# Graph layer with top-2 experts on one core: expert weights laid out along a trail of pairs, a plain scatter, rows added by VectorE

## The chip, the cores and the metric

The kernel runs on one core of a Trainium2 chip. The metric is the device time of one execution in microseconds (us), lower is better. The engines are TensorE (PE in the profile; its weight loads are listed apart as PEld), VectorE (DVE), ScalarE (ACT), GpSimd (POOL) and SyncE (SP). Each has its own sequencer, which takes the instructions of its engine one by one; what PE's sequencer does itself is listed as PEldq.

## The reference

```python
def gnn(x, w1, w2, w3, b1, b2, b3, edge_row, edge_col, edge_val):      # on layernorm(x)
    support, trans = x @ w1, x @ w2 + b2
    gate = sigmoid(x @ w3 + b3)
    agg = segment_sum(support[edge_col] * edge_val[:, None], edge_row, num_segments=n)
    return trans + gate * (relu(agg + b1) - trans)

def ffn(x, Wg, W, V, W2):                                              # on layernorm(x)
    topv, topi = top_k(x @ Wg, 2)
    gw = sum(softmax(topv)[..., None] * one_hot(topi, 8), -2)
    for e in range(8):
        y = y + gw[..., e:e+1] * ((silu(x @ W[e]) * (x @ V[e])) @ W2[e])

x = x + gnn(layernorm(x), ...)
x = x + ffn(layernorm(x), ...)
```

x is 10000 x 512 in float32, there are 5000 edges and 8 experts of 64 hidden columns (W[e], V[e]: 512 x 64, W2[e]: 64 x 512). Each row uses two experts.

## The kernel before

Three stages follow each other. Rows come in 79 tiles of 128 (TILES).

**Edges and first products.** For each tile PE forms x @ w3 and x @ w2, and 40 edge tiles are gathered, multiplied by w1 and added into `agg` by GpSimd. Matrices are split into a high and a low part (`_hi`, `_lo`), and a product is the sum of hi x hi, hi x lo and lo x hi.

**Mixing and sorting.** A tile's x1 = x + gnn is stored to `out`. Its gate logits give the best two experts. The unordered pair is one of 28 classes. Groups of four tiles (20 groups) go through `classes(g)`, which finds the pair, which of the two is first, and the shares; GpSimd scatters each row's number, 1/std and two shares to a slot of its class (`slots`). Then a short chain works out how many pages of 128 rows each class needs, and fills three tables: `pair_i` (the two experts of a page), `row_of` (its row numbers) and `tables` (1/std and shares). The weights W and V of all experts have by then been put in `wV_parts`, with [chunk, expert, hi/lo, 128] in a partition.

**Pages.** There are 106 pages (PAGES), each with rows of one class, so each with one pair of experts. GpSimd gathers the rows of a page from `out` into a ring of 10 buffers (`load_page`) and, for a page that is done, adds its result to the rows of `out` by a scatter whose DMA adds (`compute_op=ALU.add`). PE's program is written out, with this in turn s: `page_transpose(s + 2)` (four transposes), `hidden_products(s + 1)` (16 products: for each of two experts and four chunks, the high part against 256 columns [hi | lo] and the low part against 128 columns), `pair_of(s + 2)` (the expert numbers read from `pair_i` into registers of the sequencer, one `value_load` each), `h_transpose(s)` (two transposes) and `experts_out(s - 1)` (four products over 512 columns). ACT copies the high part of the page (`page_high`), copies the hi x lo half of the hidden sums (`hidden_low`), takes a sigmoid, copies hT and copies the result (`experts_copy`). DVE makes `pageT_lo`, adds the halves (`hidden_sum`), forms silu and h, and hT_lo. Semaphores order all of it; each engine works off its list in the written order.

The calls of the page stage on PE:

```python
for s in range(PAGES):
    page_transpose(s + 2)
    if s + 1 < PAGES:
        hidden_products(s + 1, pairs[s + 1])
        if s + 2 < PAGES:
            pairs[s + 2] = pair_of(s + 2)
    h_transpose(s)
    if s > 0:
        experts_out(s - 1, pairs.pop(s - 1))
```

## Time and profile before

| | |
|---|---|
| runs | 1226.11, 1227.21, 1228.67 us; median 1227.21 |
| profiled execution | 1226.42 us, its span (first to last instruction) 1224.7 us |
| busy, whole span | PE 90%, PE weight loads 78%, DVE 74%, POOL 74%, ACT 50% |
| page stage | first page read by GpSimd at 847 us, last weight load of PE at about 1217 us: 30% of the span |
| transfers | 220 MB, mean 180 GB/s |

A page of the profile lists busy times and shares, 40 slices of the span, the chain of work that ended last, and the costliest groups of instructions. Views of the trace list instructions in order of time, by line, or by source line with the first and last start. Busy PE is not PE at its peak, since matmuls overlap in the records: the distance between starts tells the pace.

### The profile page before, as it was taken

The numbers are of one execution on the slowest core, as the hardware profiler recorded it, in microseconds if no ns is written. First come the engines' busy times: TensorE is split into PE (matmuls) and PEld (weight loads), VectorE is DVE, ScalarE is ACT, GpSimd is POOL, SyncE is SP. The second block draws the span as 40 slices with busy tenths as digits, with TensorE's granted clock in tenths as the row PEclk, the third lists the DMA queues.
The fourth block names the chain that finished last, engine by engine and source line by source line (L and its number), as shares of the span: only waits on it lengthen the run. The fifth ranks groups of instructions, "written<-read, shape, count | busy, mean of one in ns | idle before, by whom it ended". The sixth has DMA issues, their size and how long they took to land. (4 is left out here: it accounts for less than half of the span.)

```text
span 1224.7 us, 23541 instructions
## 1 busy us (share of the span) xinstructions
PE 1105.8 (90%) x6486; PEld 952.0 (78%) x6486; DVE 904.4 (74%) x2165; ACT 616.2 (50%) x1503; POOL 901.6 (74%) x1007
## 2 busy tenths in 40 slices
PE   4898989999999799999998999862999999999997
PEld 2687868777778587777777877751999999999996
DVE  6567578888886588878978787851777777777775
ACT  3333334333333275666565656550566666666664
POOL 2867277767775567979898898885587878788875
PEclk9899989999999899989899999965999999999999
DMA  8999866766776786776667676612577778787620
GB/s 299 338 392 360 286 152 152 178 162 154 161 176 120 227 283 189 240 214 199 202 201 218 218 217 197 215 61 54 97 136 136 134 137 139 139 141 137 101 29 2
DMA packets 115323, 220.27 MB, mean 180 GB/s; under 512 B 21322, under 2 KB 26442, under 8 KB 115200
## 3 DMA queue, kind: packets, MB, share of 16 engines
q1 hardware_dynamic: 79520, 155.95, 39.3%
q0 software_dynamic: 35680, 62.81, 29.0%
q8 instruction: 61, 1.00, 0.3%
q14 instruction: 62, 0.51, 0.1%
HBM read 129.79 MB, written 103.05 MB: 190 GB/s over the span
## 5 line engine op out<-in xcount | busy, mean ns | idle before, releaser
L1389 PE MATMUL bank<-w_hi,xT_hi 128*128 128x512 f32 x624 | 258.1, 414 | 24.4 <-DVE gate_in L1040 19.7
L1389 PE MATMUL bank<-w_hi,xT_lo 128*128 128x512 f32 x624 | 248.6, 398 | 0.0
L1389 PE MATMUL bank<-w_lo,xT_hi 128*128 128x512 f32 x624 | 247.8, 397 | 0.0
L1548 PE MATMUL bank<-wV_parts,pageT_hi 128*128 x848 | 210.9, 339 | 1.8 <-DVE pageT_lo L969 1.8
L753 POOL DMA_INDIRECT out_rows<-page_out,row_of x106 | 169.0, 1594 | 55.4 <-issue 38.2
L1550 PE MATMUL bank<-wV_parts,pageT_lo 128*128 x848 | 189.2, 223 | 0.0
L1550 PEld LDWEIGHTS bank<-wV_parts,pageT_lo 128*128 128x128 f32 x848 | 163.5, 193 | 0.0
L1548 PEld LDWEIGHTS bank<-wV_parts,pageT_hi 128*128 128x128 f32 x848 | 160.7, 190 | 2.3 <-issue 2.2
L1389 PEld LDWEIGHTS bank<-w_hi,xT_hi 128*128 128x128 f32 x624 | 120.4, 193 | 50.8 <-DVE gate_in L1040 23.2
L741 POOL DMA_INDIRECT page_x<-out_rows,row_of x106 | 118.5, 1118 | 40.8 <-issue 30.3
L1389 PEld LDWEIGHTS bank<-w_hi,xT_lo 128*128 128x128 f32 x624 | 120.0, 192 | 27.1
L1389 PEld LDWEIGHTS bank<-w_lo,xT_hi 128*128 128x128 f32 x624 | 120.8, 194 | 23.1
L604 POOL DMA_INDIRECT agg<-messages_out,target x40 | 65.1, 1627 | 88.8 <-DVE target L1148 52.4
L705 POOL DMA_INDIRECT slots<-meta,slot_i x79 | 85.6, 1084 | 23.3 <-issue 20.0
L798 ACT ACTIVATE base_gate<-gate_in 128x512 f32<-128x512 f32 x79 | 49.7, 629 | 101.8 <-DVE gate_in L1040 101.7
L1349 DVE TENSOR_TENSOR z<-bank,z_low 128x256 f32<-128x256 f32 x106 | 45.0, 425 | 75.4 <-ACT z_low L929 75.3
L969 DVE TENSOR_TENSOR xT_lo<-xT_in,xT_hi 128x512 fp32r<-128x512 f32 x79 | 66.4, 840 | 45.1 <-ACT xT_hi L783 44.5
L558 POOL TENSOR_TENSOR a_rs<-a_ve,minus_half 128x1 f32<-128x1 f32 x79 | 51.6, 653 | 63.3 <-ACT a_ve L789 48.8
L1566 PE MATMUL bank<-wO_hi,hT 128*128 x212 | 92.6, 437 | 0.1
L1471 PEld LDWEIGHTS bank<-wg_c,x1T 128*128 128x128 f32 x632 | 78.5, 198 | 15.9 <-ACT x1T L874 13.9
L861 ACT ACTIVATE deviations<-x 128x512 f32<-128x512 f32 x79 | 49.8, 630 | 71.1 <-POOL x L672 67.8
L1471 PE MATMUL bank<-wg_c,x1T 128*128 128x8 f32 x632 | 78.1, 258 | 7.0 <-ACT x1T L874 6.8
(189 smaller groups left out, 2826.9 us busy)
## 6 DMA issues: line engine op xcount, KB each, us to landing
agg<-b_all SPq DMA_DIRECT2D x20, 1024.0 KB, 6.7
xT_in<-in_xT SPq DMA_DIRECT2D x79, 256.0 KB, 4.0
x_in<-in_x SPq DMA_DIRECT2D x79, 256.0 KB, 3.3
agg_in<-agg SPq DMA_DIRECT2D x79, 256.0 KB, 4.4
out_rows<-x SPq DMA_DIRECT2D x79, 256.0 KB, 5.1
lead_rows<-base_gate SPq DMA_DIRECT2D x35, 512.0 KB, 4.3
lead_in<-lead_rows SPq DMA_DIRECT2D x35, 512.0 KB, 5.6
slots<-page_meta SPq DMA_DIRECT2D x1, 4480.0 KB, 26.6
```

The source lines that it names most:

```text
L558: nc.gpsimd.tensor_tensor(a_rs[t % 2][:, :], a_ve[t % 2][:, :], minus_half[:, 0:1], ALU.pow).then_inc(a_rstd, 1)
L604: pool.indirect_dma_start(out=agg, out_offset=bass.IndirectOffsetOnAxis(ap=target[:, k:k + 1], axis=0), in_=edge_msg[k % EDGE_SLOTS], in_o ...
L705: pool.indirect_dma_start(out=slots, out_offset=bass.IndirectOffsetOnAxis(ap=slot_i[:, q, j:j + 1], axis=0), in_=meta[:, q, j, :], in_offs ...
L741: pool.indirect_dma_start(out=page_x[s % PAGE_RING][:, :], out_offset=None, in_=out, in_offset=bass.IndirectOffsetOnAxis(ap=row_of[:, s:s ...
L753: pool.indirect_dma_start(out=out, out_offset=bass.IndirectOffsetOnAxis(ap=row_of[:, s:s + 1], axis=0), in_=page_out[s % 3][:, :], in_offs ...
L861: nc.scalar.activation(deviations[:, :], x1[b % X1_RING][:, :], ACT.Copy, accum_out=b_sum[:, b % 2:b % 2 + 1]).then_inc(b_summed, 1)
L969: nc.vector.tensor_tensor(out, whole, f32(high), ALU.subtract).then_inc(done, 1)
L1389: last = nc.tensor.matmul(ps, a[:, c, :], b[:, c, :], start=n == 0, stop=n == len(terms) - 1)
L1471: last = nc.tensor.matmul(p_lg[:, j * NE:(j + 1) * NE], x1T[b % 2][:, c, :], wg_c[:, c, :], start=c == 0, stop=c == C - 1)
L1548: nc.tensor.matmul(out_hi_lo, hi[:, c, :], weights[:, bass.ds(pair[e] * 2 * P, 2 * P)], start=c == 0, stop=False)
L1550: done = nc.tensor.matmul(out_hi_lo[:, 0:P], lo[:, c, :], weights[:, bass.ds(pair[e] * 2 * P, P)], start=False, stop=c == C - 1)
L1566: done = nc.tensor.matmul(p_y[s % 2][:, :], hT[s % 2][:, e, :], wOp[b][:, bass.ds(pair[e], 1), :].rearrange("p a d -> p (a d)"), start=n = ...
```

## The change

The experts' weights get a new layout, `wV_trail`: 32 entries in an order TRAIL in which each of the 28 pairs stands once as two neighbours. Entry k holds [chunk, hi/lo, 128] of expert TRAIL[k]. The first 8 entries are experts 0 to 7 and are written as before; the other 24 are copies, 17 made by ACT and 7 by DVE, between the mixing stage and the pages. So the two experts of a page can be read as one operand of 2 x 128 columns, and a page's hidden sums come from 12 products of 256 columns (hi x hi, hi x lo, lo x hi per chunk), summed in PSUM. `pair_i` gets a third row, the place of the pair on the trail, and `pair_of` reads three numbers a page. The two halves need no adding, so `hidden_low`, `hidden_sum` and the DVE product for silu go; ACT uses its Silu on the sums in PSUM. DVE adds a page's rows to its result (`page_sum`, in place of ACT's copy), and the scatter writes without adding. A page's rows must therefore stay until its result is formed: the ring has 7 buffers, loaded 6 ahead, and `load_page` waits for `out_rdy` instead of `pageT_ps`. Since a pair may stand on the trail with its higher expert first, `classes(g)` has two more DVE instructions per group (`near`, and `lo_first` compared with it), and GpSimd sets one more column per class (`class_at`, 28 memsets). Two memsets of page buffers wait behind the copies.

```diff
+TRAIL = (0, 1, 2, 3, 4, 5, 6, 7, 0, 4, 7, 2, 5, 0, 3, 6, 1, 4, 6, 0, 2, 4, 1, 3, 5, 7, 1, 5, 2, 6, 3, 7)
+HALFWAY = 4
+ON_SCALAR = 17
-        wVt = sb("wV_parts", [P, C, NE, 2, P], F32R)
+        wVt = sb("wV_trail", [P, ENTRIES, C, 2, P], F32R, trail)
...
             def load_page(s):
-                    after(pool, pageT_ps, s - PAGE_RING + 1)
+                    after(pool, out_rdy, s - PAGE_RING + 1)
...
                     in_=page_out[s % 3][:, :], in_offset=None, bounds_check=ROWS - 1, oob_is_err=False,
-                    compute_op=ALU.add,
...
+            act_e.wait_ge(x1_rdy, TILES)
+            wait_parts(act_e, WVB)
+            for at in range(NE, NE + ON_SCALAR):
+                nc.scalar.activation(wVt[:, at, :, :, :], wVt[:, TRAIL[at], :, :, :], ACT.Copy).then_inc(trail_laid, 1)
...
+            def gate_of_hidden(s):
                 if s < PAGES:
                     act_e.wait_ge(z_ps, s + 1)
+                    after(act_e, h_rdy, 2 * (s - 1))
+                    nc.scalar.activation(silu[s % 2][:, :, :], by_expert(s)[:, :, 0:FE], ACT.Silu,
+                                         scale=tables[:, 1, s:s + 1]).then_inc(silu_rdy, 1)
...
+                nc.vector.scalar_tensor_tensor(near[:, 0:n], higher[:, 0:n], -(HALFWAY + 0.5), lower[:, 0:n],
+                                               ALU.add, ALU.is_lt).then_inc(code_rdy, 1)
...
+                nc.vector.tensor_tensor(lo_first[:, 0:n], lo_first[:, 0:n], near[:, 0:n],
+                                        ALU.is_equal).then_inc(lo_first_rdy, 1)
...
+            for at in range(NE + ON_SCALAR, ENTRIES):
+                nc.vector.tensor_copy(wVt[:, at, :, :, :], wVt[:, TRAIL[at], :, :, :]).then_inc(trail_laid, 1)
...
+            def page_sum(s):
+                after(dve, out_st[s % 3], 16 * (s // 3))
+                dve.wait_ge(y_ps, s + 1)
+                nc.vector.tensor_tensor(page_out[s % 3][:, :], p_y[s % 2][:, :], page_x[s % PAGE_RING][:, :],
+                                        ALU.add).then_inc(out_rdy, 1)
...
             def pair_of(s):
-                return [pe.value_load(pair_i[0:1, s, e:e + 1], min_val=0, max_val=NE - 1) for e in range(2)]
+                return [pe.value_load(pair_i[0:1, e, s:s + 1], min_val=0, max_val=last) for e, last in
+                        enumerate((NE - 1, NE - 1, ENTRIES - 2))]
...
-                for e in range(2):
-                    out_hi_lo = p_z[s % 2][:, e * 2 * P:(e + 1) * 2 * P]
-                    for c in range(C):
-                        weights = wVt[:, c, :, :, :].rearrange("p e a n -> p (e a n)")
-                        nc.tensor.matmul(out_hi_lo, hi[:, c, :], weights[:, bass.ds(pair[e] * 2 * P, 2 * P)],
-                                         start=c == 0, stop=False)
-                        done = nc.tensor.matmul(out_hi_lo[:, 0:P], lo[:, c, :], weights[:, bass.ds(pair[e] * 2 * P, P)],
-                                                start=False, stop=c == C - 1)
+                for c in range(C):
+                    for n, (rows, b) in enumerate(((hi, 0), (hi, 1), (lo, 0))):
+                        done = nc.tensor.matmul(by_expert(s), rows[:, c, :], wVt[:, bass.ds(pair[2], 2), c, b, :],
+                                                start=c + n == 0, stop=c + n == C + 1)
```

PE's program before, from the last two products of one page's hidden sums to the transposes of h. `ISA` is an instruction of the sequencer: ahead of a product it works out an address, behind TENSOR_LOAD it checks the value.

```order
L1548 ISA
L1548 MATMUL bank<-wV_parts,pageT_hi 128x256
L1550 MATMUL bank<-wV_parts,pageT_lo 128x128
L1537 TENSOR_LOAD pair_i
L1537 ISA x2
L1537 TENSOR_LOAD pair_i
L1537 ISA x2
L1558 MATMUL bank<-ident,h 128x128 [waits hT_lo,h_rdy]
L1558 MATMUL bank<-ident,h 128x128
```

The same place of the changed kernel:

```order
L1579 ISA
L1579 MATMUL bank<-wV_trail,pageT_hi 128x256
L1579 ISA
L1579 MATMUL bank<-wV_trail,pageT_hi 128x256
L1579 MATMUL bank<-wV_trail,pageT_lo 128x256
L1569 TENSOR_LOAD pair_i
L1569 ISA x2
L1569 TENSOR_LOAD pair_i
L1569 ISA x2
L1569 TENSOR_LOAD pair_i
L1569 ISA x2
L1587 MATMUL bank<-ident,h 128x128 [waits hT_lo,h_rdy]
```

A chunk has now three products on two address instructions, where it had four (two experts) on two; so the address instructions stay eight a page, the products go from 16 to 12, and one TENSOR_LOAD with its two checks is added.

DVE's program of one page before (`bank3` holds the hidden sums, `bank4` hT):

```order
L969 TENSOR_TENSOR pageT0_lo<-bank0,pageT0_hi 128x512 [waits pageT_hi]
L1349 TENSOR_TENSOR z1<-bank3,z_low1 128x256 [waits h_rdy,z_low_rdy]
L969 TENSOR_TENSOR hT0<-bank4,hT0 64x256 [waits hT_hi]
L1357 SCALAR_TENSOR_TENSOR silu1<-z1,rs_squared,sig1 128x128 [waits sig_rdy]
L1362 SCALAR_TENSOR_TENSOR h1<-z1,tables,silu1 128x128 [waits silu_rdy,hT_ps]
```

And of the changed kernel, up to the next page's `pageT_lo`:

```order
L1384 SCALAR_TENSOR_TENSOR h0<-bank2,share_rs,silu0 128x128 [waits hT_ps,silu_rdy]
L1384 SCALAR_TENSOR_TENSOR h0<-bank2,share_rs,silu0 128x128
L986 TENSOR_TENSOR hT1<-bank5,hT1 64x256 [waits hT_hi]
L1399 TENSOR_TENSOR page_out1<-bank6,page_x2 128x512 [waits y_ps,out_st1]
L986 TENSOR_TENSOR pageT0_lo<-bank0,pageT0_hi 128x512 [waits pageT_hi]
```

Two instructions left the page (z, silu), and `page_out` over 512 columns came in, behind hT.

## Rows read from the trace of the kernel before

**Rows 1.** Stretches: length, busy of PE, PEld, DVE, ACT, POOL, granted clock, DMA, GB/s.

```profile
500.00:600.00 100.00, 91.14 (x476) 75.87 (x477) 85.54 (x197) 60.20 (x163) 85.34 (x93) 0.91 0.72 214
1000.00:1050.00 50.00, 50.00 (x384) 46.60 (x383) 37.02 (x90) 32.03 (x75) 40.08 (x30) 1.00 0.77 136
```

**Rows 2.** Timeline of the weight loads of one page: start, length, engine, line.

```profile
1000.76 0.59 PEld L1394 LDWEIGHTS bank<-ident,page_x 128*128 128x128 f32 x4
1001.31 0.19 PEld L1548 LDWEIGHTS bank<-wV_parts,pageT_hi 128*128 128x128 f32 x1
1001.42 0.19 PEld L1550 LDWEIGHTS bank<-wV_parts,pageT_lo 128*128 128x128 f32 x1
...
1003.17 0.20 PEld L1558 LDWEIGHTS bank<-ident,h 128*128 128x128 f32 x2
1003.34 0.19 PEld L1566 LDWEIGHTS bank<-wO_hi,hT 128*128 128x128 f32 x1
...
1004.15 0.59 PEld L1394 LDWEIGHTS bank<-ident,page_x 128*128 128x128 f32 x4
```

**Rows 3.** Sequencer, 852.5 to 858.7 us: ns min/median/max, first and last start.

```profile
L1537 PEldq TENSOR_LOAD <-pair_i x4: 301/310/489, 852.0 to 854.2; - x4
...
L1548 PEldq FUSED_REGOPS  x16: 46/46/65, 854.8 to 858.5; - x16
...
L1548 PE MATMUL bank<-wV_parts,pageT_hi x8: 522/522/577, 855.0 to 858.0; 128*128 x8
```

**Rows 4.** The same within one page: loads to 1004.6 and to 1004.7 us, address instructions.

```profile
L1537 PEldq TENSOR_LOAD <-pair_i x2: 298/300/303, 1001.3 to 1001.9; - x2
...
L1537 PEldq TENSOR_LOAD <-pair_i x3: 298/303/306, 1001.3 to 1004.6; - x3
...
L1548 PEldq FUSED_REGOPS  x8: 46/46/60, 1003.5 to 1004.5; - x8
...
L1566 PEldq FUSED_REGOPS  x2: 51/51/51, 1002.8 to 1003.1; - x2
```

**Rows 5.** The loads over 862.5 to 905 us, and over 862.5 to 1207 us.

```profile
L1537 PEldq TENSOR_LOAD <-pair_i x26: 298/302/306, 862.7 to 903.5; - x26
...
L1537 PEldq TENSOR_LOAD <-pair_i x204: 298/303/345, 862.7 to 1205.5; - x102
```

**Rows 6.** The chain that ended last, in order of time, at the second page.

```profile
863.80 0.22 issue
```

**Rows 7.** GpSimd by line, 900 to 1000 us: busy us, mean ns, idle before and releaser.

```profile
L753 POOL DMA_INDIRECT out_rows<-page_out,row_of x30 | 47.9, 1596 | 11.9 <-issue 11.9
L741 POOL DMA_INDIRECT page_x<-out_rows,row_of x30 | 33.1, 1103 | 9.2 <-issue 8.9 <-ACT page_out L948 0.3
```

**Rows 8.** VectorE by line, 900 to 1000 us.

```profile
L969 DVE TENSOR_TENSOR pageT_lo<-bank,pageT_hi 128x512 fp32r<-128x512 f32 x30 | 20.8, 692 | 0.9
L1362 DVE SCALAR_TENSOR_TENSOR h<-z,tables,silu 128x128 f32<-128x128 f32 x60 | 18.6, 350 | 3.1
L969 DVE TENSOR_TENSOR hT<-bank,hT 64x256 fp32r<-64x256 f32 x29 | 12.4, 428 | 0.9
```

**Rows 9.** Timeline between the mixing stage and the pages.

```profile
823.86 0.19 ACT L892 ACTIVATE meta<-half_gap 128x3 f32<-128x3 f32 x1
...
832.45 0.51 DVE L1333 CAST pair_i<-bank 1x106 int32<-1x106 f32 x2
...
844.83 0.66 PEld L1526 LDWEIGHTS bank<-ident,page_meta 106*128 106x128 f32 x4 [12.91 <-DMA page_meta<-slots,page_i]
```

**Rows 10.** Single lines, ns min/median/max: ACT copies, class memsets, a small DVE instruction.

```profile
L772 ACT ACTIVATE wO_hi<-stage x2: 1892/1900/1909, 543.9 to 562.1; 128x2048 fp32r<-128x2048 f32 x2
...
L777 ACT ACTIVATE w_hi<-stage x8: 630/630/633, 11.3 to 23.8; 128x512 fp32r<-128x512 f32 x8
...
L618 POOL MEMSET class_lo<- x28: 112/113/114, 32.0 to 34.3; 128x1 f32 x28
...
L1244 DVE SCALAR_TENSOR_TENSOR code<-lower,higher x20: 146/158/196, 457.0 to 822.2; 128x4 f32<-128x4 f32 x19, 128x3 f32<-128x3 f32 x1
```

More of the change, by code:

```diff
@@ L47, in gnn_experts_kernel @@
     NCLS = len(CLASSES)
+    PAIRS = [(a, b) if b - a <= HALFWAY else (b, a) for a, b in CLASSES]
+    PAIR_AT = [list(zip(TRAIL, TRAIL[1:])).index(pair) for pair in PAIRS]
+    ENTRIES = len(TRAIL)
+    assert TRAIL[:NE] == tuple(range(NE)) and HALFWAY == NE // 2
     PAGES = (ROWS + NCLS * (P - 1)) // P
@@ L118, in gnn_experts_kernel @@
         ids = sb("ids", [P, TILES])
-        b2_all = sb("b2_all", [P, D])
-        b3_all = sb("b3_all", [P, D])
+        biases = ExitStack()
+        b2_all = sb("b2_all", [P, D], F32, biases)
+        b3_all = sb("b3_all", [P, D], F32, biases)
+        biases.close()
+        hT = [sb(f"hT{i}", [P, 2, P], F32R) for i in range(2)]
+        silu = [sb(f"silu{i}", [P, 2, FE]) for i in range(2)]
+        share_rs = sb("share_rs", [P, 2, P])
         wg_raw = sb("wg_raw", [P, C, NE])
@@ L170, in gnn_experts_kernel @@
         edge_stage.close()
-        wVt = sb("wV_parts", [P, C, NE, 2, P], F32R)
         wOp = parts("wO", [P, NE, D])
+        trail = ExitStack()
+        wVt = sb("wV_trail", [P, ENTRIES, C, 2, P], F32R, trail)
+        trail.close()
+        first_entries = sb("first_entries", [P, NE, C, 2, P], F32R)
         dense = ExitStack()
-        stage = [sb(f"stage{i}", [P, C, D], F32, dense) for i in range(2)]
         w2p = parts("w2", [P, C, D], dense)
@@ L195, in gnn_experts_kernel @@
         x1T = [sb(f"x1T{i}", [P, C, P], F32, dense) for i in range(2)]
+        staged = ExitStack()
+        stage = [sb(f"stage{i}", [P, C, D], F32, staged) for i in range(2)]
+        staged.close()
+        blank = ExitStack()
+        page_meta = sb("page_meta", [P, BLANK], F32, blank)
+        class_n = sb("class_n", [NCLS, 1], F32, blank)
+        class_full = sb("class_full", [NCLS, CAP_PAGES], F32, blank)
+        class_pages = sb("class_pages", [NCLS, 1], F32, blank)
+        class_first = sb("class_first", [NCLS, 1], F32, blank)
@@ new lines, in gnn_experts_kernel @@
+        class_end = sb("class_end", [NCLS, 1], F32, blank)
+        class_shift = sb("class_shift", [NCLS, 1], F32, blank)
+        begun = sb("begun", [NCLS, PAGES], F32, blank)
+        in_class = sb("in_class", [NCLS, PAGES], F32, blank)
+        page_row = sb("page_row", [NCLS, PAGES], F32, blank)
+        page_i = sb("page_i", [PAGES, 1], I32, blank)
+        blank.close()
+        early = ExitStack()
+        page_out = [sb(f"page_out{i}", [P, D], F32, early) for i in range(3)]
+        page_x = [sb(f"page_x{i}", [P, D], F32, early) for i in range(EARLY_PAGES)]
@@ L747, in _ @@
             pool.wait_ge(row_rdy, 1)
-            for s in range(PAGE_RING - 2):
+            pool.wait_ge(blank_rdy, 4 + PAGE_RING)
+            for s in range(PAGE_RING - 1):
                 load_page(s)
             for s in range(PAGES):
-                load_page(s + PAGE_RING - 2)
+                load_page(s + PAGE_RING - 1)
                 pool.wait_ge(out_rdy, s + 1)
@@ L1096, in _ @@
             dve.wait_ge(setup_ps, 1)
-            for i in range(2):
+            for i in range(3):
                 nc.vector.tensor_copy(class_cols[:, i + 1:i + 2],
@@ L1304, in _ @@
                                      float(NOWHERE)).then_inc(blank_rdy, 1)
-            for p in range(EARLY_PAGES, PAGE_RING):
-                nc.vector.memset(page_x[p][:, :], 0.0).then_inc(blank_rdy, 1)
             dve.wait_ge(class_ps, 1)
@@ L1379, in _ @@
                 page_low(s + 2)
-                hidden_sum(s + 1)
+                hidden(s + 1)
                 hT_low(s)
-                hidden(s + 1)
+                if s > 0:
+                    page_sum(s - 1)
+            page_sum(PAGES - 1)
         @block.tensor
```

146 lines of the change are left out of this document (59 added, 87 removed).

## The prediction, made before the changed kernel ran

> **What bounds the kernel now.** Three views of the page stage, in this order. First the stretches: over 1000 to 1050 us PE is busy all 50 us at full clock, POOL 40, DVE 37, ACT 32 [rows 1]. So the array of TensorE sets the pace. Next the weight loads of one page in order of time [rows 2]; the reader is to look at the distance of starts, not at the lengths. From 1000.76 to 1004.15 us is one page: 3.39 us. The four page transposes take 0.55 us, the hidden products 1.86 us (1001.31 to 1003.17), the two transposes of h 0.17, the four products of `experts_out` 0.81. Within the hidden products the starts are 0.115 us apart, whether the product has 256 columns (L1548) or 128 (L1550): the pace there is that of the weight loads, not of the columns.
>
> The third view is what PE's sequencer does itself, and it is easily passed over, since it counts as busy time of nobody. It reads the experts' numbers of each page with `value_load`, two a page, each some 303 ns by its record [rows 3]. But the record is not the price. In the start of the page stage, with the array waiting, the four loads start between 852.0 and 854.2 us and the first address instruction behind them at 854.8 [rows 3]: four loads with their checks fill 2.8 us, the first of them cold. In the steady state two loads of one page start at 1001.3 and the next page's first at 1004.6 [rows 4]; over 862.7 to 903.5 us there are 26 loads [rows 5]. The two loads of that page start at 1001.3 and 1001.9, 0.6 us apart to the tenth [rows 4]; the four at the start give 2.8 / 4 = 0.70 with a cold one among them (a record of 0.49 us instead of 0.30). I take 0.65 us for a load with its two checks. So a page costs the sequencer 1.3 us of loads, in which it hands nothing to the array; the array lives on what was queued before.
>
> How long is the sequencer's whole page? After the start it is behind (the array stood still 0.22 us for want of instructions at 863.80 [rows 6]) and then catches up, so there it runs at its own speed. 26 loads are 13 pages, and the last start is a second load: (903.5 - 0.65 - 862.7) / 12 = 3.35 us a page. Over the whole loop it is (1205.5 - 0.65 - 862.7) / 101 = 3.39 us, the array's pace [rows 5]. **So PE has two clocks that are nearly equal: array 3.39 us a page, sequencer 3.35.** The first is the bound by 0.04 us only.
>
> **The change on PE, in the page loop.** Array: 16 hidden products become 12, each with its weight load. A product of 512 columns takes 0.81 / 3.5, about 0.23 us, so 256 columns take 0.115 and fit under a load's 0.115; that the sum goes over two experts' 128 columns apart I cost at nothing. 4 x 0.115 = 0.46 us less: array 3.39 - 0.46 = 2.93 us a page. Sequencer: eight address instructions a page before and after, the same waits, but a third `value_load`: plus 0.65 us. Products and weight loads cost it next to nothing: the eight address instructions of the hidden products, with two products behind each, start 1.0 / 7 = 0.14 us apart, and the two of `experts_out` 0.3 us apart with one more between them, so 0.15 with one product each [rows 4]. Four fewer products give back between 0 and 0.1 us. Its page comes to 3.35 + 0.65 = 4.00 us, less a little: 3.99. The ends: 3.90, if the fewer products give 0.1; 4.04, if the sequencer never waited before, so that all of 3.39 is its own. Both are over the array's 2.93 and over the old pace of 3.39. The third number removes four array products and costs more sequencer time than they were worth, and the array will stand still about a microsecond a page.
>
> The trace bears the load's price out: 0.65 us. The Trainium skill's page "DMA: Bandwidth & Descriptors", section "Latency and other measured facts", states a floor of about 600 ns for a `tensor_load`. By its figure the new page would be an estimated 3.95 us and the stage 4 us shorter than by the rows; the rows decide.
>
> The pace holds from the third page on: 103 intervals (loads of pages 2 to 105). 103 x (3.99 - 3.39) = +61.8 us.
>
> **The other engines in the loop** only need to fit into 3.99 us. POOL: a gather of 1.10 and a scatter of 1.60, with 0.30 of issue each, are 3.30 us now [rows 7]. The scatter that doesn't add isn't in this loop; bounds are the gather's 1.10 and 1.60 as now, and I take 1.1, since it moves the same rows. That makes 2.8 us, and 3.3 at worst: hidden either way. DVE: pageT_lo 0.69, two h of 0.35, hT 0.43 [rows 8], and `page_sum`, 512 columns out of PSUM with one operand in SBUF, as pageT_lo: 0.69. Sum 2.5 us, hidden. ACT loses two copies and has some 1.4 us. `load_page` waits for a result that the scatter ahead of it has already waited for, and loads 6 pages ahead, 24 us, so the shorter ring costs nothing.
>
> **Outside the loop.** Before the first hidden products there are six loads instead of four, 1.3 us; the products behind them run at half clock (0.43 us a pair [rows 3]), and four fewer give back up to 0.85: +0.6, ends 0 and 1.3. The trail: ACT has nothing to do from 824.05 us to the time the page table lands at 844.83 [rows 9]. A copy of 1024 columns lies between those of 512 (0.63) and 2048 (1.90) [rows 10], on the line between them 1.05: 17 x 1.05 = 17.9, done at 842. DVE starts its 7 behind `pair_i` at 833; at twice pageT_lo's 0.69 they take 9.7, done at 842.7, and the two memsets before the table is in. Both are covered by the DMA of the table; if that cover were gone they would cost 18 us. GpSimd's 28 more memsets: 84 took 2.3 us, so 0.8, of which 0.4 is taken. In the mixing stage DVE gets 40 more small instructions, 0.16 us by their record [rows 10], about half of it when they follow each other: 3.2 to 6.3 us in DVE, which is busy 86 of 100 us there [rows 1]; not all of it is on the path: +1.5, ends 0 and 5. At the end the last page needs no copy and addition of halves and no product for silu, and the last scatters are shorter: -2, ends -3 and -1.
>
> Sum: 61.8 + 0.6 + 0.4 + 1.5 - 2 = +62.3 us. Profiled execution: 1226.4 + 62.3 = 1288.7; against the median of 1227.2, 1289.5, so 1290.
>
> **Rivals.**
>
> A. *The loads stay hidden, and the array sets the pace.* For it: they were hidden until now, with PE busy 50 of 50 us. Then a page takes 2.93 us: 103 x 0.46 = 47 us less, 1180 us. Against it: a queue hides a delay, but not a sequencer that needs more time per page than the array, and it needs 3.35 already [rows 5]. The Trainium skill's page "TensorE: Matmul & The Clock Gate" (opening table) gives TensorE a queue 64 deep; by that, a page's products could all be queued while it loads, and this rival would gain, if depth were what counts. The case turns on whether a page's loads are really spent one after another with its other instructions; it decides from a sequencer page under 3.39 us. Chance 0.09.
>
> B. *POOL sets the pace.* If the loads are hidden and the plain scatter takes 1.6 us as the adding one, POOL's 3.30 us a page bounds: 1218 to 1227 us. Chance 0.02.
>
> C. *The clock falls in the new gaps.* With the array idle a quarter of a page the granted clock may drop, as it did around 500 to 600 us with PE busy 91%, where it was 0.91 on average [rows 1]. At half clock the array's page is about twice 2.93, over 5.5 us, but then it has no gaps, and the slack afterwards makes up for part. A page of 4.2 us instead of 3.99 gives 22 us more: 1310, up to 1325. Chance 0.08.
>
> The forecast has 0.81. Its range: from 103 x 0.51 = 52.5, less 3, 1277, to 103 x 0.65 = 67 plus 6, 1300. The range given reaches from 1276 into C, to 1307. A measurement of this kernel tells 0.2% (2.5 us) from no change. Slower: forecast and C, 0.89; faster: A and half of B, 0.10; same 0.01.
>
> **What would show it.** Right: in the page stage three TENSOR_LOADs a page, 0.65 us apart, and firsts of successive pages 3.9 to 4.04 us apart; PE busy about three quarters, with the idle time of a microsecond ahead of the transposes of h put down to issue; hidden products 0.115 us apart; POOL's scatter at about 1.1 us; the copies of the trail done before 844 us. Wrong: pages 2.9 us apart (A), a scatter of 1.6 us back to back with gathers (B), a granted clock under 0.95 in the stage (C), or a load that costs the sequencer less than 0.65 us when it is one of three.

## The result, and the profile after

The changed kernel takes 1295.51 us (median; 1295.39 to 1295.79), the kernel before 1226.66 us: 1.056 times as long, 95% interval 1.054 to 1.058. The profiled execution took 1295.39 us with a span of 1293.7 us, against a span of 1224.7 us before: 69.0 us more. The trace puts them into three places. The first register load of page 2 starts 2.9 us later, the 103 pages from there to page 105 take 61.6 us more, and what follows page 105's first load 4.5 us more. Some executions of a kernel show a slower state (1253 to 1258 us for the kernel before, 1224 us for one of e6) and are left out of all medians and ratios.

The loop first. These are the changed kernel's instructions of the line that loads a page's numbers (count, ns min/median/max, first and last start), over the loop:

```profile
L1569 PEldq TENSOR_LOAD <-pair_i x312: 293/301/578, 861.7 to 1274.0; - x156
L1569 PEldq FUSED_REGOPS  x312: 146/151/151, 862.1 to 1274.3; - x156
L1569 PEldq SEQ_ASSERT  x312: 18/18/18, 862.3 to 1274.5; - x156
```

312 loads are 104 pages, and the last start is a third load, 1.3 us behind its page's first: (1274.0 - 1.3 - 861.7) / 103 = 3.99 us a page, where it was 3.39 [rows 5]. Within one page the loads start 0.64 us apart, in medians over 90 pages 0.645: 0.359 us until the next instruction after the load, 0.209 for the register operation of its check, 0.077 for the assertion. All 25 instructions of the sequencer's page have such spacings; their medians add up to 3.87 us, and odd gaps of some 0.15 us, one now and then, add 0.12 a page. The sequencer never stops, so the page is its work.

The weight loads of the same kernel in one page (start, length, engine, line, what was idle before):

```profile
1001.66 0.19 PEld L1579 LDWEIGHTS bank<-wV_trail,pageT_lo 128*128 128x128 f32 x1
1001.78 0.31 PEld L1579 LDWEIGHTS bank<-wV_trail,pageT_hi 128*128 128x128 f32 x2
1002.02 0.19 PEld L1579 LDWEIGHTS bank<-wV_trail,pageT_lo 128*128 128x128 f32 x1
1003.07 0.20 PEld L1587 LDWEIGHTS bank<-ident,h 128*128 128x128 f32 x2 [0.87 <-issue]
1003.33 0.19 PEld L1595 LDWEIGHTS bank<-wO_hi,hT 128*128 128x128 f32 x1
...
1004.13 0.59 PEld L1424 LDWEIGHTS bank<-ident,page_x 128*128 128x128 f32 x4
1004.69 0.30 PEld L1579 LDWEIGHTS bank<-wV_trail,pageT_hi 128*128 128x128 f32 x2
```

The array gets through what is queued and stands still 0.87 us ahead of the transposes of h; before there was no such gap [rows 2]. What it waited for is "issue", not an engine. Three products start within 0.36 us, 0.12 apart. The stretches (columns as in [rows 1]):

```profile
500.00:600.00 100.00, 92.22 (x488) 77.74 (x488) 86.57 (x204) 60.03 (x163) 86.32 (x93) 0.91 0.72 218
900.00:1250.00 350.00, 290.31 (x1934) 249.72 (x1932) 212.34 (x438) 118.26 (x263) 178.31 (x176) 1.00 0.33 106
```

PE falls from all of its time to 83%, at a granted clock of 1.00; GpSimd has half of its time free. GpSimd and VectorE by line, 900 to 1000 us (busy us, mean ns, idle before and releaser):

```profile
L768 POOL DMA_INDIRECT page_x<-out_rows,row_of x26 | 26.6, 1024 | 9.1 <-issue 9.1
L781 POOL DMA_INDIRECT out_rows<-page_out,row_of x25 | 25.4, 1016 | 39.8 <-DVE page_out L1399 37.1 <-issue 2.6
...
L986 DVE TENSOR_TENSOR pageT_lo<-bank,pageT_hi 128x512 fp32r<-128x512 f32 x25 | 17.3, 692 | 7.6 <-ACT pageT_hi L958 7.6
L1399 DVE TENSOR_TENSOR page_out<-bank,page_x 128x512 f32<-128x512 f32 x25 | 17.3, 692 | 6.3 <-PE bank L1595 6.3
```

The plain scatter is issued in 1.02 us where the adding one took 1.60 [rows 7], and it waits for `page_out`; VectorE's sum takes 0.69 us, as `pageT_lo`.

Then the start. The timeline of ScalarE, VectorE and GpSimd between the mixing stage and the pages:

```profile
822.84 0.19 ACT L919 ACTIVATE meta<-half_gap 128x3 f32<-128x3 f32 x1
822.93 16.18 ACT L949 ACTIVATE wV_trail<-wV_trail 128x1024 fp32r<-128x1024 f32 x17
...
831.22 4.28 DVE L1358 CAST wV_trail<-wV_trail 128x1024 fp32r<-128x1024 f32 x7
835.56 1.02 DVE L1364 MEMSET page_x<- 128x512 f32 x2
...
830.08 0.96 POOL L732 DMA_INDIRECT slots<-meta,slot_i  x1 [0.30 <-issue]
831.35 4.99 POOL L732 DMA_INDIRECT slots<-meta,slot_i  x1 [0.31 <-issue]
836.64 0.96 POOL L732 DMA_INDIRECT slots<-meta,slot_i  x1 [0.30 <-issue]
```

The copies end at 839.1 us (ScalarE) and 835.5 (VectorE), well ahead of the table. But one of GpSimd's last scatters into the slots takes 4.99 us instead of 0.96, over just the time of VectorE's seven copies. The chain that ended last passes there (start, us, what):

```profile
839.79 8.19 DMA page_meta<-slots,page_i
847.99 0.04 issue
848.03 1.00 PE bank L1557 x4
```

The table of pages is in at 848.03 us, 3.2 us later than the 844.83 of [rows 9], although the mixing stage ended 1.0 us earlier (822.84 against 823.86). From that end to the table it is 25.19 us, where it was 20.97: 4.2 us more.

The end: the timeline of GpSimd's last scatters, and then GpSimd's last DRAIN in this kernel and in the kernel before (length in ns, start):

```profile
1282.02 0.98 POOL L781 DMA_INDIRECT out_rows<-page_out,row_of  x1 [0.43 <-issue]
1283.31 0.98 POOL L781 DMA_INDIRECT out_rows<-page_out,row_of  x1 [0.31 <-issue]
```

```profile
L98 POOLq DRAIN  x1: 10448/10448/10448, 1283.0 to 1283.0; - x1
```

```profile
L89 POOLq DRAIN  x1: 4750/4750/4750, 1219.7 to 1219.7; - x1
```

From the start of the last scatter to the last instruction it is 10.3 us, before 4.1 us. In that time lies only the DRAIN of GpSimd, 10.45 us where before it was 4.75; the last transfer had landed by 1285.4 us, 8.3 us ahead of the end.

### The profile page after: what moved, and what is told of

Read it like the earlier page. It is cut to its first block and busy times, and to the rows that moved or that the text cites. A ratio compares the mean times of both kernels' runs of the same rounds, so it can differ in the third digit from the quotient of the medians.

```text
span 1293.7 us, 22590 instructions
## 1 busy us (share of the span) xinstructions
PE 1100.2 (85%) x6065; PEld 920.9 (71%) x6065; DVE 902.4 (70%) x2105; ACT 548.2 (42%) x1309; POOL 836.6 (65%) x1035
## 5 line engine op out<-in xcount | busy, mean ns | idle before, releaser
L781 POOL DMA_INDIRECT out_rows<-page_out,row_of x106 | 107.5, 1014 | 184.9 <-DVE page_out L1399 171.3
L1579 PE MATMUL bank<-wV_trail,pageT_hi 128*128 x848 | 167.3, 294 | 3.1 <-issue 3.1
L768 POOL DMA_INDIRECT page_x<-out_rows,row_of x106 | 108.3, 1021 | 42.1 <-issue 42.1
L1579 PEld LDWEIGHTS bank<-wV_trail,pageT_hi 128*128 128x128 f32 x848 | 131.8, 191 | 3.6 <-issue 3.5
L1579 PE MATMUL bank<-wV_trail,pageT_lo 128*128 x424 | 119.9, 283 | 0.0
L958 ACT ACTIVATE pageT_hi<-bank 128x512 fp32r<-128x512 f32 x106 | 63.4, 598 | 116.1 <-PE bank L1424 116.1
L1384 DVE SCALAR_TENSOR_TENSOR h<-bank,share_rs,silu 128x128 f32<-128x128 f32 x212 | 64.6, 346 | 59.9 <-ACT silu L964 59.9
L1587 PE MATMUL bank<-ident,h 128*128 128x128 f32 x212 | 43.4, 286 | 70.3 <-issue 63.6
L986 DVE TENSOR_TENSOR pageT_lo<-bank,pageT_hi 128x512 fp32r<-128x512 f32 x106 | 73.3, 692 | 37.5 <-ACT pageT_hi L958 37.5
L1399 DVE TENSOR_TENSOR page_out<-bank,page_x 128x512 f32<-128x512 f32 x106 | 73.3, 692 | 26.7 <-PE bank L1595 26.5
```

What stands on the lines that cost most here:

```text
L768: pool.indirect_dma_start(out=page_x[s % PAGE_RING][:, :], out_offset=None, in_=out, in_offset=bass.IndirectOffsetOnAxis(ap=row_of[:, s:s ...
L781: pool.indirect_dma_start(out=out, out_offset=bass.IndirectOffsetOnAxis(ap=row_of[:, s:s + 1], axis=0), in_=page_out[s % 3][:, :], in_offs ...
L958: nc.scalar.activation(pageT[s % 2][0][:, :, :], chunked(p_pageT[s % 2]), ACT.Copy).then_inc(pageT_hi, 1)
L986: nc.vector.tensor_tensor(out, whole, f32(high), ALU.subtract).then_inc(done, 1)
L1384: nc.vector.scalar_tensor_tensor(h[q][:, e, :, :], by_expert(s)[:, e, FE:].unsqueeze(1).to_broadcast([P, 2, FE]), share_rs[:, e, s:s + 1], ...
L1399: nc.vector.tensor_tensor(page_out[s % 3][:, :], p_y[s % 2][:, :], page_x[s % PAGE_RING][:, :], ALU.add).then_inc(out_rdy, 1)
```

## The experiments

"Page" is the mean distance of page scatters, from the fifth to the 103rd; "end" is the time from the start of the last scatter to the start of the last instruction. Both are of one trace, all in us; each ratio is to runs of the kernel before made with it. e1, e4 and e8 compute something else: e1 uses wrong weights, e4 adds each row once too often, e8 loses the rows that should be added to.

```
                               median   ratio to before (95%)   page   first scatter   end
before                         1226.7                           3.394      867.9        4.1
after                          1295.5   1.056 (1.054-1.058)     3.991      870.5       10.3
e1 two loads                   1230.2   1.004 (1.003-1.006)     3.342      870.4       10.3
e2 one instruction             1201.7   0.981 (0.979-0.983)     3.080      871.3       10.3
e3 third load before           1329.2   1.086 (1.084-1.088)     4.385      866.7        4.1
e4 scatter adds                1305.3   1.066 (1.063-1.069)     4.084      871.6        7.5
e5 load elsewhere              1197.8   0.976 (0.973-0.978)     3.031      873.2       10.3
e6 four pages a load           1194.6   0.973 (0.969-0.976)     3.033      869.6       10.3
e7 copies by ScalarE           1292.6   1.055 (1.052-1.059)     3.991      866.4       10.3
e8 before, plain scatter       1243.2   1.015 (1.012-1.017)     3.574      868.3        3.4
e9 e6 and e7                   1192.1   0.972 (0.970-0.974)     3.034      862.6       10.3
e10 before, one instruction    1225.1   0.998 (0.996-1.000)     3.399      869.0        4.1
e11 three unchecked loads      1215.9   0.991 (0.988-0.994)     3.188      873.2       10.3
e12 e9, wait before drain      1192.0   0.974 (0.970-0.978)     3.031      862.5       11.6
```

**The theory**: TensorE's sequencer sets the page, and the third load is the 0.6 us. **Its rival**: the load count is innocent, and something else in the new form of the work (split operand, ring freed by VectorE, sum on VectorE) holds the page.

### e1: two loads a page in the changed kernel

```diff
-                return [pe.value_load(pair_i[0:1, e, s:s + 1], min_val=0, max_val=last) for e, last in
-                        enumerate((NE - 1, NE - 1, ENTRIES - 2))]
+                pair = [pe.value_load(pair_i[0:1, e, s:s + 1], min_val=0, max_val=NE - 1) for e in range(2)]
+                return [pair[0], pair[1], pair[0]]
```

> The changed kernel with two loaded numbers a page instead of three: the entry of the trail is not loaded, the first expert's number stands in for it (so most pages use another pair's weights in the hidden products; the work is the same in size). Theory, TensorE's sequencer sets the page: each load with its check took 0.645 us of the changed kernel's 3.99 us page, so the page falls to 3.35 us, and the time by 103 x 0.645 = 66 us and two loads before the first page (1.3 us), to 1228 us (1224 to 1233). Rival, the loads are innocent and what sets 3.99 us is the new form of the work (twelve products over a split operand, the ring of seven pages that VectorE frees, the sum on VectorE): the page stays at 3.99 us and the time at 1294 to 1296 us.

Measured 1230.2 us and a page of 3.34 us; the rival is out. With two loads the sequencer's page (medians 3.23 us and 0.12 of gaps) is what is seen, although the array has four products a page less than before. The loop is some 5 us shorter than before (3.34 against 3.39), and the first scatter 2.5 us later and the end 6.2 us longer use that up.

### e3: a third load in the kernel before

```diff
-                return [pe.value_load(pair_i[0:1, s, e:e + 1], min_val=0, max_val=NE - 1) for e in range(2)]
+                pair = [pe.value_load(pair_i[0:1, s, e:e + 1], min_val=0, max_val=NE - 1) for e in range(2)]
+                pe.value_load(pair_i[0:1, s, 0:1], min_val=0, max_val=NE - 1)
+                return pair
```

> The kernel before with a third loaded and checked number a page on TensorE that nobody uses. Theory, sequencer: the sequencer's page was 3.35 us against the 3.39 us measured, so the page grows to 3.35 + 0.65 = 4.0 us (3.95 to 4.05), the time by 103 x 0.61 = 63 us and 1.3 us ahead of the first page, to 1291 us (1284 to 1297). Rival, a load more is hidden behind the matmuls that are still queued: 1227 us, or a few us more.

Slower, as the theory says, but by 103 us instead of 63. The page is 4.39 us, not 4.0. The lines of its loads over the whole run:

```profile
L1537 PEldq TENSOR_LOAD <-pair_i x212: 298/305/992, 848.8 to 1307.9; - x106
L1538 PEldq TENSOR_LOAD <-pair_i x106: 296/302/316, 850.3 to 1308.6; - x106
```

Some loads of the first line take up to 0.99 us. They are the first loads of the pages: over the loop their mean is 0.63 us (median 0.67), against 0.30. That is the missing 0.33 us a page (3.39 + 0.65 + 0.33 = 4.37). GpSimd's timeline at 1001 us, and then the load's own row:

```profile
1000.57 1.05 POOL L741 DMA_INDIRECT page_x<-out_rows,row_of  x1 [0.31 <-issue]
```

```profile
L1537 PEldq TENSOR_LOAD <-pair_i x1: 848/848/848, 1001.1 to 1001.1; - x1
```

It starts inside a gather of page rows and ends 0.35 us after it. The table groups the loads of one number from 862 us on by how long after the start of a gather they start (median length, us; number in brackets):

```
                              0-0.2      0.2-0.4    0.4-0.6    0.6-0.8    0.8-1.0    1.0-1.2
adding scatter   e3           0.32 (4)   0.82 (9)   0.84 (24)  0.70 (46)  0.54 (19)  0.30 (5)
                 e4           0.39 (1)   0.90 (1)   0.85 (2)   0.67 (5)   0.43 (38)  0.31 (44)
plain scatter    e8           0.44 (8)   0.57 (44)  0.49 (42)  0.30 (4)   0.30 (5)   0.30 (14)
                 e11          0.42 (5)   0.56 (6)   0.41 (43)  0.31 (46)  0.31 (19)  0.30 (81)
```

A load that starts 0.4 us or more into a gather waits until some 1.1 us after the gather's start in kernels whose page scatter adds, until some 0.67 us where it is plain, and then takes its 0.30 us; one that starts later or outside takes 0.30 us from the start. Those that start at 0.2 to 0.4 us wait until 0.5 to 0.6 us (plain) or 0.9 to 1.0 us (adding) in the median. Of the 18 loads that start in the first 0.2 us, eight are not held (0.30 to 0.34 us), and none takes over 0.60. Loads inside a scatter take 0.30 us too. In the kernel before, none of these loads fell into the first 1.4 us of a gather, and none took over 0.35 us; in the changed kernel three fell into the first 0.8 us, and two of them took 0.58 and 0.37 us.

### e8 and e4: the kind of the scatter by itself

e8, in the kernel before:

```diff
                     in_=page_out[s % 3][:, :], in_offset=None, bounds_check=ROWS - 1, oob_is_err=False,
-                    compute_op=ALU.add,
```

e4, in the changed kernel:

```diff
                     in_=page_out[s % 3][:, :], in_offset=None, bounds_check=ROWS - 1, oob_is_err=False,
+                    compute_op=ALU.add,
```

> The kernel before with the page scatter plain instead of adding (the gathered rows are then overwritten by the experts' part and not added to it). It asks for the tail and for GpSimd's share. The scatter's mean goes from 1.59 to 1.01 us, which the loop does not feel, since TensorE sets it (page 3.39 us). Theory, a plain scatter makes the end longer: from the start of the last scatter to the end it was 4.1 us before, 7.5 us in the changed kernel with an adding scatter and 10.3 us with a plain one, so here it grows from 4.1 to 7 us, and the time from 1226.5 to 1229 us. Rival, it shortens the end by the 0.6 us that the issue is shorter: 1226 us. The other part of the change's longer end, 3.4 us, is then not the scatter's.

> The changed kernel with the page scatter adding into the output again, as before (each row is then added once too often). It asks two things. The tail: after its last transfer the changed kernel took 8.4 us to end, before it was 1.5 us, with GpSimd's last drain 10.45 us against 4.75 us long. Theory, the plain scatter leaves more for the last drain: the drain is back at 4.8 us and the time falls by 5 to 7 us, to 1289 to 1291 us. Rival, the longer drain is not of the scatter's kind: it stays at 10.4 us, and the time at 1295 to 1296 us. The price: the mean span of the scatter was 1.60 us adding and 1.01 us plain; it goes to 1.6 us, GpSimd's page to 2.7 us of 3.99 us, which costs the loop nothing.

Both came out slower than either theory had it: e8 at 1243.2 us, 14 over the theory's 1229, and e4 at 1305.3, 9 over the rival's 1296. In both, moving GpSimd's instructions against TensorE's put first loads into gathers. An example from e8: GpSimd's timeline, and then the row of a page's two loads, 0.574 and 0.307 us:

```profile
1001.75 1.14 POOL L741 DMA_INDIRECT page_x<-out_rows,row_of  x1 [0.31 <-issue]
```

```profile
L1536 PEldq TENSOR_LOAD <-pair_i x2: 307/440/574, 1002.1 to 1003.1; - x2
```

The mean first load there is 0.49 us, 0.18 longer, and so is the page; in e4 the first load's mean is 0.39 us and both are 0.09 longer. For the end, the theory falls as well: a plain scatter shortens it in the kernel before (4.1 to 3.4 us, by the shorter issue), and the adding one in the changed kernel leaves 7.5 of 10.3 us. So the kind of scatter is a part of it in one kernel only, and at least 3.4 us have another cause.

### e2, e5, e6, e11: making the loads cheaper, the computation complete

e2 lays the numbers side by side and loads three registers with one instruction:

```diff
-        pair_i = sb("pair_i", [1, 3, PAGES], I32, early)
+        pair_i = sb("pair_i", [1, PAGES, 3], I32, early)
...
+                _, pair = nc.values_load_multi_w_load_instructions(
+                    pair_i[0:1, s, 0:3], [mybir.EngineType.PE], min_val=0, max_val=ENTRIES - 2,
+                    skip_runtime_bounds_check_because="numbers of classes come from memsets")
...
```

e5 is e2 with the load in another place (the edit against e2):

```diff
                     hidden_products(s + 1, pairs[s + 1])
-                    if s + 2 < PAGES:
-                        pairs[s + 2] = pair_of(s + 2)
                 h_transpose(s)
                 if s > 0:
                     experts_out(s - 1, pairs.pop(s - 1))
+                if s + 2 < PAGES:
+                    pairs[s + 2] = pair_of(s + 2)
```

e6 is e2 with the numbers of four pages in one instruction:

```diff
+                if s % 4 == 0:
+                    got = min(4, PAGES - s)
+                    _, loaded = nc.values_load_multi_w_load_instructions(
+                        pair_i[0:1, 3 * s:3 * (s + got)], [mybir.EngineType.PE], min_val=0, max_val=ENTRIES - 2,
+                        skip_runtime_bounds_check_because="numbers of classes come from memsets")
...
```

e11 keeps three instructions and drops the check:

```diff
-                return [pe.value_load(pair_i[0:1, e, s:s + 1], min_val=0, max_val=last) for e, last in
-                        enumerate((NE - 1, NE - 1, ENTRIES - 2))]
+                return [nc.values_load(pair_i[0:1, e, s:s + 1], engines=[mybir.EngineType.PE], min_val=0, max_val=last,
+                                       skip_runtime_bounds_check_because="numbers of classes come from memsets")
+                        for e, last in enumerate((NE - 1, NE - 1, ENTRIES - 2))]
```

> The changed kernel, complete, with the three numbers of a page side by side in memory and loaded by one instruction into three registers, without the check of their bounds. Theory, sequencer: three loads of 0.645 us give way to one of about 0.36 us, which leaves the sequencer 3.87 - 1.58 = 2.3 us a page, so the array's own work sets the page, predicted at 2.93 us and with the products at the 0.12 us that the changed kernel's trace shows (12 x 0.005 more) 2.99 us; 103 x (3.99 - 2.99) = 103 us less, and some 3 us less before the first page: 1190 us (1180 to 1200). Rival, the new form of the work holds the page: 1292 to 1296 us. Second rival, a load of three registers costs three loads of 0.36 us: the sequencer's page is 3.87 - 0.86 = 3.0 us and the time much the same as by the theory, told apart by the spacing of the instructions behind the load.

> The one-instruction version with the load moved from behind the hidden products to behind the output products, so that it falls elsewhere against GpSimd's row gathers. In the one-instruction version the load took 0.76 to 1.19 us instead of 0.30 in all 100 pages looked at, and ended 0.37 us after the end of GpSimd's gather of page rows (1.02 us long) that was under way when it began. Theory, a register load of TensorE does not get through while GpSimd issues such a gather: outside it the load is back at 0.30 us, the sequencer's page at about 2.4 us, the array's work sets the page at 2.96 us (288.8 us busy of 300 at 3.08 us a page), and the time falls by 105 x 0.12 = 12 us to 1189 us (1186 to 1194), unless the load meets the gather in its new place too. Rival, three registers or the matmuls still queued make the load long: it stays at 0.8 to 1.05 us and the page at 3.08 us, 1200 to 1203 us.

> The one-instruction version with the twelve numbers of four pages loaded by one instruction in every fourth page, at the old place. Theory of the gather: the wait of some 0.7 us comes once in four pages and is hidden by the matmuls still queued (nine weight loads of 0.12 us); the array sets the page at 2.96 us: 1189 us (1186 to 1194). Rival, registers cost one by one (0.3 us each): a load of 3.6 us in every fourth page would empty the array for 2.6 us there, 0.65 us a page more: 1255 us or more.

> The changed kernel, complete, with its three loads a page as before but without the check of their bounds. Theory, the sequencer is busy with a load for 0.36 us and with its check (one register and one assert instruction) for 0.285 us: the sequencer's page is 3.87 - 0.86 = 3.01 us, with the 0.12 us of odd gaps 3.13 us, against 3.03 us of the array; first loads that fall into a GpSimd gather wait up to 0.27 us, so the page is 3.13 to 3.4 us and the time 1295.5 - 105 x (0.59 to 0.86) = 1205 to 1234 us, likeliest 1215 us. Rival, the check runs beside other work: 1290 us or more.

The rows of the register loads (ns min/median/max), one fence each for e2, e5, e6 and e11:

```profile
L1569 PEldq TENSOR_LOAD <-pair_i x91: 763/1022/1172, 900.4 to 1177.4; - x91
```

```profile
L1569 PEldq TENSOR_LOAD <-pair_i x103: 762/776/1045, 870.0 to 1178.5; - x103
```

```profile
L1573 PEldq TENSOR_LOAD <-pair_i x25: 832/1083/1120, 879.6 to 1171.0; - x25
```

```profile
L1569 PEldq TENSOR_LOAD <-pair_i x312: 296/306/574, 864.0 to 1194.5; - x156
```

All four beat the kernel before, e11 by 0.9% only. In e11 the checks alone are gone, 0.285 us each: forecast 1215, measured 1215.9. The one instruction of e2 did not cost 0.36 us as I had expected, but 0.77 for three registers, and 1.02 where it met a gather; so e2 missed its range by 2 us (1201.7 against 1180 to 1200). Part of e5's theory falls with that: its load is 0.776 us, not 0.30, since three registers take that long anywhere. What held is the other part: 71 of some 100 loads start 0.6 to 0.8 us into a gather, where they don't wait, and the page falls from 3.08 to 3.03 us, 105 x 0.05 = 5 us of the 12 forecast; the first scatter lies 1.8 us later and takes some of it back. Twelve registers take 0.83 us at least and 1.08 in the median, which rules out e6's rival of 3.6 us; why most of those loads are the longer kind is open.

The page of 3.03 us in e5 and e6 was forecast as 2.96 us, and both missed their range of 1186 to 1194 us (1197.8 and 1194.6). It is now the array's. e9 shows it below.

### e10: the one instruction in the kernel before

```diff
+                _, pair = nc.values_load_multi_w_load_instructions(
+                    pair_i[0:1, s, 0:2], [mybir.EngineType.PE], min_val=0, max_val=NE - 1,
+                    skip_runtime_bounds_check_because="numbers of classes come from memsets")
...
```

> The kernel before with its two numbers a page loaded by one instruction without the check of bounds. It asks whether the array or the sequencer held its page of 3.39 us. Theory, both did: the spacings of a page's weight loads add up to 3.40 us by themselves, so although the sequencer's page falls from 3.39 us to 2.8 us or less, the page stays at 3.39 us: 1226 us (1222 to 1229). Rival, the sequencer alone set it and the array only followed: the page falls towards 3.0 us, 1185 to 1200 us, and the changed kernel's smaller array work was worth little.

Nothing is gained (1225.1 us, page 3.40), although the load of two registers is now 0.54 us in place of two loads with checks, 1.29. Its loads, and then its stretch:

```profile
L1537 PEldq TENSOR_LOAD <-pair_i x92: 532/536/552, 870.0 to 1179.2; - x92
```

```profile
900.00:1200.00 300.00, 300.00 (x2298) 280.06 (x2296) 222.21 (x531) 189.63 (x442) 238.20 (x177) 1.00 0.71 121
```

Read with e1 this is the heart of the case. **Before, the array (3.40 us a page by e10) and the sequencer (3.34 by e1, with two loads and the changed kernel's products) were both at the limit.** The slack may have been smaller still: the spacings of the sequencer's own 22 instructions in the kernel before add up to 3.26 us of medians and 0.13 of odd gaps, all of its 3.39; no run tells whether a full array holds some of them back. A cheaper load alone gains nothing (e10), less array work alone gains 5 us in the loop (e1), both together gain 32 us in all (e6), and less array work bought with a checked load loses 69.

### e7: all copies of the trail on ScalarE

```diff
-ON_SCALAR = 17
+ON_SCALAR = 24
```

> The changed kernel with all 24 copies of the trail on ScalarE instead of 17, none on VectorE. It asks why one of GpSimd's scatters into the slots took 4.99 us instead of 0.96 there, which put the table of pages 3 us back. Theory, VectorE's seven copies (0.61 us each, 4.3 us in a row, under way in just that time) held GpSimd up: without them the scatter takes 0.96 us, the table lands 3 to 4 us earlier, but ScalarE's copies (0.95 us each) now end 6.7 us later, at about 846 us, before the table is there (847); time 1291 to 1293 us. Rival, the scatter is long for a reason of its own: it stays at 5 us and the time at 1295 to 1297 us.

1292.6 us, as the theory has it; the 2.9 us are no more than the spread of its executions (1291.2 to 1297.4), so the trace has to decide. GpSimd's scatters at the place of the long one:

```profile
829.64 0.96 POOL L732 DMA_INDIRECT slots<-meta,slot_i  x1 [0.30 <-issue]
830.90 0.95 POOL L732 DMA_INDIRECT slots<-meta,slot_i  x1 [0.30 <-issue]
832.16 0.96 POOL L732 DMA_INDIRECT slots<-meta,slot_i  x1 [0.30 <-issue]
```

From the end of the mixing stage to the table it is 21.21 us again instead of 25.19, and the first page scatter starts 4.15 us earlier, although ScalarE's copies end at 845.3 us, after the table (843.6) and not before it. In all seven traces with copies on VectorE one such scatter takes 4.99 or 5.00 us, in none of the seven others does any at this place. So it was VectorE's copies that held GpSimd up.

### e9 and e12: both findings together, and the end

e9 is e6 with `ON_SCALAR = 24`. e12 is e9 with this at the end of GpSimd's program:

```diff
+            for i in range(3):
+                pool.wait_ge(out_st[i], 16 * ((PAGES + 2 - i) // 3))
```

> Both findings together, the computation complete: twelve numbers of four pages a load (1195.5 us by itself) and all copies of the trail on ScalarE (3 us less by itself, since GpSimd's scatter is 0.96 us instead of 4.99 us and the first page scatter starts 4.15 us sooner). The two lie in different stages, so they add: 1191.5 us (1188 to 1195), array-bound at 3.03 us a page. Rival, the copies' gain is lost where the first page's products now wait for the last copy or for the register load: 1195 to 1197 us.

> The version with both findings (1192.1 us), complete, and GpSimd waiting ahead of its last drain until every page scatter has landed (as SyncE does already). It asks for the tail: in every kernel with the changed kernel's pages and a plain scatter the last drain takes 10.45 us, from just before the last scatter is issued, although that scatter lands within 3 us. Theory, the drain is long because a scatter is under way when it begins: it then starts 2 to 3 us later and is short (under 2 us), and the end comes 4 to 6 us sooner: 1187 us. Rival, the drain takes its time whatever is under way: it starts later and stays some 8 to 10 us long, and the time is 1192 to 1195 us.

e9 takes 1192.1 us, 0.972 of the kernel before (0.970 to 0.974), and is the best version here. Its stretch, and in the second fence the timeline of one page of its weight loads:

```profile
900.00:1150.00 250.00, 249.87 (x1813) 231.04 (x1814) 199.32 (x412) 102.37 (x247) 168.35 (x166) 1.00 0.43 141
```

```profile
1000.35 0.30 PEld L1589 LDWEIGHTS bank<-wV_trail,pageT_hi 128*128 128x128 f32 x2
...
1001.80 0.24 PEld L1597 LDWEIGHTS bank<-ident,h 128*128 128x128 f32 x2
1002.01 0.19 PEld L1605 LDWEIGHTS bank<-wO_hi,hT 128*128 128x128 f32 x1
...
1002.82 0.60 PEld L1424 LDWEIGHTS bank<-ident,page_x 128*128 128x128 f32 x4
1003.38 0.30 PEld L1589 LDWEIGHTS bank<-wV_trail,pageT_hi 128*128 128x128 f32 x2
```

PE is busy all of its time again, and a page goes from 1000.35 to 1003.38: 1.45 us of hidden products, 0.21 of transposes of h, 0.81 of output products, 0.56 of page transposes. This is the array's page of the changed kernel, 3.03 us.

In e12 the wait put the drain behind the landing of every scatter, and it still took 9.13 us (1179.35 to 1188.48 in the trace), with nothing under way that the trace shows. The rival holds, and the time is the same. What the length of the last drain depends on stays open: 4.75 us before, 4.83 in e3, 3.51 in e8, 8.83 in e4, 10.45 in every version of the changed kernel with a plain scatter but e12. The longer end is 6.2 us of the 69.

## Why the prediction was right, and where it was off

**The bound, and the loop (+61.8 forecast, +61.6 measured).** The bound, the load's price and the pace came out as forecast. A checked load costs the sequencer 0.645 us (forecast 0.65), its page is 3.99 us (forecast 3.99), the array stands still ahead of the transposes of h in every page (0.85 us in the median by the weight loads), put down to issue, and the granted clock stays at 1.00, which ends rival C. Rival A, that the loads stay hidden, is refuted by e1 and e3; rival B by GpSimd's 178 us of 350. What the prediction called nearly equal clocks, 3.39 and 3.35, e10 and e1 show one by one. That 0.2 us agree is partly luck: if the sequencer's own page was 3.39 before, the third load made it 4.04, the forecast's upper end, and cheaper other instructions gave 0.05 back: two of the eight address instructions of the hidden products fell from 0.138 to 0.124 us.

**The load's price and the page that speaks of it.** A load's own record is 0.30 us, and its whole price in the sequencer without a check 0.36 us, by the changed kernel's trace and e11's. The Trainium skill's page "DMA: Bandwidth & Descriptors", section "Latency and other measured facts", has about 600 ns as the floor of a `tensor_load`; the rows here are below it for a load alone, and the measurement decides. By the queue 64 deep of the Trainium skill's page "TensorE: Matmul & The Clock Gate" (opening table) rival A would have had a chance; the trace shows the array run dry in every page.

**The array's page (2.93 forecast, 3.03 measured in e5, e6 and e9).** Mis-sized by two terms that cost nothing in the changed kernel, since the sequencer hid them: a product of 256 columns over two experts' parts takes 0.12 us, not 0.115 (12 x 0.005 = 0.06), which the prediction costed at nothing, and the transposes of h 0.21, not 0.17. No run separates the split from the columns. With this array page e9 and e6 take 1192 to 1195 us, where rival A had 1180.

**"PE busy about three quarters": 83%.** A matmul's length in the profile overlaps the next one's start, so the 3.99 - 3.03 = 0.96 us a page in which the array has nothing to do show as 0.68 (59.7 us idle of 350, 87.7 pages).

**The start: the step that failed.** "Both are covered by the DMA of the table." The copies were shorter than forecast, 0.95 us each on ScalarE (1.05) and 0.61 on VectorE (1.39), and done in time. But the step asked only when they end, not whom they disturb meanwhile: the table's DMA could not be issued, because VectorE's copies held up GpSimd's scatter ahead of it. Price 0 forecast, 4.2 us measured, of which e7 gives 4.0 back. The Trainium skill says this on its page "SBUF — State Buffer", section "SBUF: two separate sides": VectorE and GpSimd share a pair of ports, a copy of fp32 from SBUF to SBUF takes it for itself, and GpSimd cannot write descriptors meanwhile. The trace agrees, with 4.99 us against 0.96, and e7 shows it by taking the copies away. The forecast of 1.9 us for what lies ahead of the copies (1.5 in the mixing stage and 0.4 for memsets) is not tested by the -1.0 us of these two traces: the mixing stage ends at 820.6 to 826.0 us in the four traces with the old one and at 822.0 to 828.5 us in the ten with the new one, 1.0 us later on average and far within the spread. The step to the first products came out at -0.3 us for +0.6.

**The end (-2 forecast, +4.5 measured).** From page 105's first load to the last scatter's start it is 1.7 us less, as forecast. From there to the end it is 6.2 us more, 5.7 of them GpSimd's longer drain, which was not in the sum at all and whose cause is open.

All terms: -1.0 + 4.2 - 0.3 + 61.6 - 1.7 + 6.2 = 69.0 us, where 62.3 was forecast. What the sum missed lies outside the loop, and the range held it.

## What to carry to other kernels

Read the sequencer's own instructions of an engine as a second clock beside its busy time; when both are near the limit, a change must relieve both, and the one that trades array work for register loads loses. Load all numbers of several iterations with one instruction, and give up a bounds check only where the values are bounded by construction: here that turned a loss of 69 us into a gain of 35. When work is laid into an idle engine's time, ask which other engine it locks out there, not only whether it ends in time.

## What the hardware showed that was not expected

- One instruction that loads registers of TensorE: 0.30 us for one register, 0.54 for two (e10), 0.77 for three (e5), but 0.83 to 1.12 for twelve (e6).
- Most register loads of TensorE that start in the first part of a GpSimd gather wait: up to 0.99 us for one register in e3. How far that part reaches went with the kind of the page scatter beside it (0.67 us plain, 1.1 us adding). The link is by the loads' places in four traces and by e5, in which the load was moved; no run took the gather away, and the mechanism is open.
- Seven fp32 copies on VectorE, 0.61 us each, held one GpSimd scatter for 4.99 us, to 0.8 us past their end.
- GpSimd's last drain took 3.5 to 10.5 us by kernel, and 9.1 us with all transfers landed.
